# A row block fetched row by row from two hardware queues in a graph-convolution kernel

### What does this kernel compute?

```python
def _egnn_conv(x, src, dst, edge_attr, W_msg, W_edge, W_root, b):
    msg = x[src] @ W_msg + edge_attr @ W_edge          # x 6250x96, edge_attr 200000x32
    agg = jax.ops.segment_max(msg, dst, num_segments=x.shape[0])
    agg = jnp.where(jnp.isneginf(agg), 0.0, agg)
    return agg + x @ W_root + b
h = jnp.maximum(_layernorm(x, axis=-1), 0.0)
c1 = jax.nn.leaky_relu(_egnn_conv(h, src, dst, edge_attr, W1_msg, W1_edge, W1_root, b1))
c2 = jax.nn.leaky_relu(_egnn_conv(c1, src, dst, edge_attr, W2_msg, W2_edge, W2_root, b2))
return x + c2
```

### Which lines change?

The hot steps are now those of groups 0, 2, 4 and 5, so there are still four in a chunk. Step 3 of group 6 is no longer made by TensorE. In the second chunk of each round, and in the first chunk of a layer's first round, GpSimd gathers it. In the first chunk of every other round (27 per layer) it is fetched with 128 DMAs of one row (384 bytes) each: 80 from SyncE's queue, 48 from ScalarE's. The row numbers are loaded into registers from DRAM, 16 or 8 at a time. SyncE issues 48 rows in the second chunk of the round before, and 32 at the start of the chunk itself; ScalarE issues 8 rows behind each of six of its eight copies of a round. Both wait, before the first of them, for the maxima of that half to be stored. The loops over the rounds have their first and last round written out.

```diff
-HOT = {0: 3, 2: 3, 4: 3, 6: 3}
+HOT = {0: 3, 2: 3, 4: 3, 5: 3, 6: 3}
 HOTS = len(HOT)
+ROWWISE = 6
+HOT_GROUPS = [g for g in HOT if g != ROWWISE]
+BLOCKS = len(HOT_GROUPS)
+SYNC_ROWS = 80
+BATCH = 16
+SYNC_FETCHES = [(first, BATCH, first // BATCH) for first in range(0, SYNC_ROWS, BATCH)]
+SCALAR_FETCHES = [(first, BATCH // 2, (first - SYNC_ROWS) // BATCH) for first in range(SYNC_ROWS, P, BATCH // 2)]
...
+        def fetch_rows(eng, chunk, fetch, landed):
+
+            first, count, part = fetch
+            eng.nop(nofuse=True)
+            _, rows = nc.values_load_multi_w_load_instructions(
+                hot_src[bass.ds(chunk, 1), 0, BLOCKS * P + first:BLOCKS * P + first + count], engines=[eng.engine],
+                min_val=0, max_val=NODE_ROWS - 1,
+                skip_runtime_bounds_check_because="src holds node numbers, as for the indirect gathers")
+            for p, row in enumerate(rows, first):
+                eng.dma_start(ring_step(ROWWISE, HOT[ROWWISE])[p:p + 1, :], y_table[bass.ds(row, 1), :]
+                              ).then_inc(landed[part], 16)
...
             def edge_round(i, m):
                 for half in range(2):
+                    if half == 0 and not first_round(i):
+                        for fetch in SYNC_FETCHES[3:]:
+                            fetch_rows(sp, 2 * i, fetch, sync_rows_in)
                     sp.wait_ge(hot_tile_ready, 2 * m + half + 1)
                     load_hot(bass.ds(2 * i + half + 2, 1), half)
+                    if half == 1 and not last_round(i):
+                        sp.wait_ge(maxima_stored[0], 32 * (m + 1))
+                        sp.wait_ge(steps_done, CHUNK * (2 * m + 1) + 1)
+                        for fetch in SYNC_FETCHES[:3]:
+                            fetch_rows(sp, 2 * i + 2, fetch, sync_rows_in)
...
                             for j in range(GROUP):
-                                if HOT.get(g) == j:
+                                if g in HOT_GROUPS and HOT[g] == j:
+                                    continue
+                                if g == ROWWISE and HOT[g] == j and half == 0 and not first_round(i):
                                     continue
...
-                        for q in range(HOTS):
-                            hots = HOTS * (2 * m + half) + q + 1
+                        fetches = []
+                        if half == 0 and not first_round(i):
+                            fetches = [(2 * i, fetch) for fetch in SCALAR_FETCHES[4:]]
+                        if half == 1 and not last_round(i):
+                            fetches = [(2 * i + 2, fetch) for fetch in SCALAR_FETCHES[:4]]
+                        for q in range(BLOCKS):
+                            hots = BLOCKS * (2 * m + half) + q + 1
                             act.wait_ge(hot_ready, hots)
...
                             nc.scalar.copy(hot_parts[:, q, :], hot_bank(half, q)).then_inc(hot_copied, 1)
+                            if fetches:
+                                if half == 1 and q == 0:
+                                    act.wait_ge(maxima_stored[0], 32 * (m + 1))
+                                    act.wait_ge(steps_done, CHUNK * (2 * m + 1) + 1)
+                                fetch_rows(act, *fetches.pop(0), scalar_rows_in)
...
+                    if g == ROWWISE and half == 0:
+                        dve.wait_ge(gathered[slot], 16 * ((GROUP - 1) * (m + 1) + layer + 1))
+                        if not first_round(i):
+                            for landed in (*sync_rows_in, *scalar_rows_in):
+                                dve.wait_ge(landed, 16 * BATCH * (m - layer))
```

More of the change, by code:

```diff
@@ L98 @@
 EARLY_SIGNS = UNDER_SIGNS + EARLY_COLS - ROWS_UNDER
-assert HOTS * NODE_TILES * P // 2 <= ROWS_UNDER * SEARCH
+assert BLOCKS * NODE_TILES * P // 2 <= ROWS_UNDER * SEARCH
 LATE_SIGNS = EARLY_SIGNS + SEARCH_COLS - EARLY_COLS
@@ L142, in build @@
         rows_sb = search_space[:, :].rearrange("p (k c) -> p k c", c=SEARCH)
-        wide = search_space[:, 0:HOTS * NODE_TILES * P // 2].bitcast(bf16).rearrange(
+        wide = search_space[:, 0:BLOCKS * NODE_TILES * P // 2].bitcast(bf16).rearrange(
             "p (q k e) -> p q k e", k=NODE_TILES, e=P)
@@ L149, in build @@
         tile_row = sb("tile_row", [P, NODE_TILES], bf16)
-        hot_sb = sb("hot_sb", [P, 2, HOTS * P], i32)
-        hot_tile = sb("hot_tile", [P, 2, HOTS * P], bf16)
+        hot_sb = sb("hot_sb", [P, 2, BLOCKS * P], i32)
+        hot_tile = sb("hot_tile", [P, 2, BLOCKS * P], bf16)
         minus_base = sb("minus_base", [P, 1])
@@ L175, in build @@
         res = y_sb
-        hot_parts = y_and_h[:, :, :].rearrange("p a c -> p (a c)")[:, 0:HOTS * 3 * D].rearrange(
-            "p (q c) -> p q c", q=HOTS)
+        hot_parts = y_and_h[:, :, :].rearrange("p a c -> p (a c)")[:, 0:BLOCKS * 3 * D].rearrange(
+            "p (q c) -> p q c", q=BLOCKS)
         stats = sb("stats", [P, 4, NODE_TILES])
@@ L206, in hot_bank @@
         def hot_bank(half, q):
-            bank = 6 + (half * HOTS + q) % 2
+            bank = 6 + (half * BLOCKS + q) % 2
             return psum[:, 512 * bank:512 * bank + 3 * D]
         def hot_ids(half):
-            words = HOTS * P // 2
+            words = BLOCKS * P // 2
             return psum[:, 512 * HOT_TILE_BANK + half * words:512 * HOT_TILE_BANK + (half + 1) * words]
@@ L263, in build @@
         gathered = [sem(f"gathered{s}") for s in range(2 * CHUNK_GROUPS)]
+        sync_rows_in = [sem(f"sync_rows_in{b}") for b in range(SYNC_ROWS // BATCH)]
+        scalar_rows_in = [sem(f"scalar_rows_in{b}") for b in range((P - SYNC_ROWS) // BATCH)]
         edge_ready = sem("edge_ready")
@@ L297, in rounds, with first_round, last_round @@
         def rounds(eng, layer, body, after_first=None):
[L299 to L307, removed]
+            first = ROUNDS * layer
+            body(0, first)
+            if after_first:
+                after_first()
+            with eng.Fori(1, ROUNDS - 1) as i:
+                body(i, i + first)
+            body(ROUNDS - 1, first + ROUNDS - 1)
+        def first_round(i):
+            return isinstance(i, int) and i == 0
+        def last_round(i):
+            return isinstance(i, int) and i == ROUNDS - 1
+        def fetch_rows(eng, chunk, fetch, landed):
[8 more added lines that the diff above has]
+                              ).then_inc(landed[part], 16)
         def past(n):
@@ L349, in load_hot @@
             def load_hot(c, half):
-                sp.dma_start(hot_sb[:, half, :], hot_src[c, :, :].rearrange("a b c -> (a b) c")
-                             .to_broadcast((P, HOTS * P))).then_inc(hot_in[half], 16)
+                sp.dma_start(hot_sb[:, half, :], hot_src[c, :, 0:BLOCKS * P].rearrange("a b c -> (a b) c")
+                             .to_broadcast((P, BLOCKS * P))).then_inc(hot_in[half], 16)
             def load_edges(c, half):
@@ L493, in find_late_rows @@
                 pool.wait_ge(late_found, 2)
-                pool.wait_ge(hot_ready, HOTS * CHUNKS)
+                pool.wait_ge(hot_ready, BLOCKS * CHUNKS)
             def gather_late_rows(b):
@@ L679, in hot_round @@
                         if past(2 * m + half):
-                            act.wait_ge(onehot_ready, HOTS * (2 * m + half))
+                            act.wait_ge(onehot_ready, BLOCKS * (2 * m + half))
                         place_hot(1 - half)
-                        for q in range(HOTS):
-                            hots = HOTS * (2 * m + half) + q + 1
+                        fetches = []
[5 more added lines that the diff above has]
+                            hots = BLOCKS * (2 * m + half) + q + 1
                             act.wait_ge(hot_ready, hots)
-                            if past(hots - HOTS):
-                                act.wait_ge(hot_msg_ready, hots - HOTS)
+                            if past(hots - BLOCKS):
+                                act.wait_ge(hot_msg_ready, hots - BLOCKS)
                             nc.scalar.copy(hot_parts[:, q, :], hot_bank(half, q)).then_inc(hot_copied, 1)
+                            if fetches:
[3 more added lines that the diff above has]
+                                fetch_rows(act, *fetches.pop(0), scalar_rows_in)
                 rounds(act, layer, hot_round, count_other_rows if layer == 0 else None)
@@ L851, in edge_round @@
                         dve.wait_ge(cut_ready, 2 * m + half + 1)
-                        own_messages(m, half, 0)
-                        if 0 in HOT:
+                        own_messages(i, m, half, 0)
+                        if 0 in HOT_GROUPS:
                             hot_message(m, half, 0)
@@ L860, in edge_round @@
                             scan_step(m, half, g, 1)
-                            if g + 1 in HOT:
+                            if g + 1 in HOT_GROUPS:
                                 hot_message(m, half, g + 1)
@@ L864, in edge_round, with own_messages @@
```

(45 more changed lines are left out.)

### Where does the old version spend its time?

One profiled execution on the slowest core, in us unless ns is written; L12 is line 12 of the kernel. 1 busy time (PEld: TensorE's weight loads), 2 busy tenths in 40 slices (PEclk: granted clock), 3 DMA queues, 4 the chain that ended last, 5 costly groups with the idle time before them and its releaser, 6 DMA issues. The chain is left out here.

```text
span 3628.0 us, 69057 instructions
## 1 busy us (share of the span) xinstructions
PE 3350.9 (92%) x24911; PEld 2631.3 (73%) x24911; DVE 3093.1 (85%) x5372; ACT 361.7 (10%) x803; POOL 2716.4 (75%) x2866
## 2 busy tenths in 40 slices
PE   6999999999999999999599999999999999999980
PEld 5777777777777777777477777777777777777760
DVE  7998888888888888888668888888888888888882
ACT  7200000000000000000220000000000000000000
POOL 7777777777777777777767777777777777777775
PEclk7999999999999999999679999999999999999995
DMA  6333333333333333333323333333333333333333
GB/s 196 104 117 110 109 109 110 110 109 109 110 109 109 109 110 109 109 110 109 112 76 110 110 109 109 109 110 109 109 109 110 109 109 110 110 109 109 110 109 103
DMA packets 181539, 402.15 MB, mean 111 GB/s; under 512 B 70406, under 2 KB 76230, under 8 KB 181254
## 3 DMA queue, kind: packets, MB, share of 16 engines
q1 hardware_dynamic: 89030, 253.01, 18.4%
q0 software_dynamic: 92480, 148.78, 17.8%
HBM read 240.11 MB, written 161.46 MB: 111 GB/s over the span
## 5 line engine op out<-in xcount | busy, mean ns | idle before, releaser
L478 POOL DMA_INDIRECT ring<-y_table,meta_sb x2688 | 2553.4, 950 | 835.1 <-issue 816.9
L1078 PE MATMUL psum<-y_parts,search_space 128*128 128x288 bf16 x21952 | 2765.0, 286 | 7.7 <-DVE search_space L808 7.7
L1078 PEld LDWEIGHTS psum<-y_parts,search_space 128*128 128x128 bf16 x21952 | 2155.4, 99 | 528.4 <-DVE search_space L808 7.9
L808 DVE TENSOR_TENSOR search_space<-psum,tile_no 128x6272 bf16<-128x6272 bf16 x448 | 1530.7, 3417 | 4.9 <-ACT tile_no L700 4.8
L904 DVE SCALAR_TENSOR_TENSOR ring<-ring,cut 128x96 f32<-128x96 f32 x3135 | 991.0, 316 | 61.8
L879 DVE TENSOR_TENSOR ring<-ring,psum 128x288 f32<-128x288 f32 (+1 forms) x784 | 387.8, 495 | 339.0 <-DMA ring<-y_table,meta_sb 278.4
L1065 PE MATMUL psum<-w_edge_sb,ea 128*128 128x288 f32 (+1 forms) x1568 | 537.4, 450 | 97.1 <-DVE ring L879 94.2
L687 ACT COPY y_and_h<-psum 128x288 f32<-128x288 f32 x448 | 178.7, 399 | 3071.9 <-PE psum L1078 3059.3
L1065 PEld LDWEIGHTS psum<-w_edge_sb,ea 128*128 128x128 f32 x1568 | 259.5, 190 | 241.9 <-DVE ring L879 166.1
L886 DVE TENSOR_REDUCE ring<-y_and_h 128x96 f32<-128x288 f32 x448 | 213.6, 477 | 4.4 <-ACT y_and_h L687 4.3
L1074 PEld LDWEIGHTS psum<-w_edge_sb,ea 128*128 128x128 f32 x896 | 170.7, 191 | 48.4 <-ACT y_and_h L687 1.0
(11 more groups left out here) (87 smaller groups left out, 304.0 us busy)
## 6 DMA issues: line engine op xcount, KB each, us to landing
maxima<-ring SPq DMA_DIRECT2D x112, 960.0 KB, 3.8
ea<-ea_t SPq DMA_DIRECT2D x114, 448.0 KB
ring<-y_table,meta_sb POOLq DMA_INDIRECT x2688, 2.4
maxima<-ring SPq DMA_DIRECT2D x112, 384.0 KB, 2.3
hot_sb<-hot_src SPq DMA_DIRECT2D x114, 256.0 KB
y_table<-y_and_h SPq DMA_DIRECT2D x18, 240.0 KB, 2.6
meta_sb<-meta SPq DMA_DIRECT2D x114, 28.5 KB
rest<-x_rows SPq DMA_DIRECT2D x9, 240.0 KB, 3.5
```

The lines of the kernel that those rows point to most:

```text
L478: pool.indirect_dma_start(out=ring_step(slot, j), out_offset=None, in_=y_table[:, :], in_offset=bass.IndirectOffsetOnAxis(ap=meta_sb[:, ha ...
L808: nc.vector.tensor_tensor(wide[:, q, :, :], hot_ids(half).bitcast(bf16)[:, q * P:(q + 1) * P].unsqueeze(1).to_broadcast((P, NODE_TILES, P) ...
L1078: last = nc.tensor.matmul(hot_bank(half, q), wide[:, q, k, :], y_parts[:, k, :, :].rearrange("p s d -> p (s d)"), start=False, stop=k == N ...
```

### How fast was the old version?

| what | value |
|---|---|
| time, median of 3 executions | 3626.44 us (3621.6 to 3627.59) |
| profiled execution, its own time | 3629.85 us |
| profiled execution, span | 3628.0 us |
| mean granted TensorE clock | 0.967 |
| TensorE busy | 3350.9 us (92%) |
| VectorE busy | 3093.1 us (85%) |
| GpSimd busy | 2716.4 us (75%) |
| ScalarE busy | 361.7 us (10%) |
| DMA, mean over the span | 111 GB/s |

### What happened to the run time?

New time over old: 1.0727, so slower.

| | before | changed |
|---|---|---|
| time, median | 3626.77 us | 3890.37 us (3880.21 to 3896.85) |
| ratio | | 1.0727, 95% interval 1.0702 to 1.0753 |
| span of the profiled execution | 3628.0 us | 3878.3 us |
| mean granted TensorE clock | 0.967 | 0.940 |
| GpSimd busy | 2716.4 us | 2662.4 us |

The kernel became 264 us slower.

What follows compares the result with a forecast made beforehand. GpSimd's gathers were taken to bound the edge rounds at about 60 us each. Saving 54 x 1.26 = 68 us, less about 15 us for TensorE's small slack, gave 3574 us, between 3550 and 3665.

Steps and rivals of the forecast that it cites:

- What bounds the kernel, and the gain: Edge rounds: GpSimd's gathers, 1.26 us each, set the pace; one fewer in 54 rounds saves 68 us, most reaching the end.
- The 15 us taken off: Deducted from the 68 us because TensorE's slack is small and its hot products of groups 4 and 5 now adjoin.
- SyncE has room enough: SyncE's 80 rows take 43 us of a 60 us round, in two portions of 26 and 17 us.
- stores that come some microseconds later: SyncE's maxima stores, delayed some microseconds by its row fetches; GpSimd has most of a round of room for them.
- the estimate: Price of a SyncE row: two register-addressed issues start 0.54 us apart.
- The strongest counter-case: ScalarE rows cost 0.8 us or more, delaying PSUM copies; 3 us a round, ending near 3720 us; slower: 0.24.

### Why was the prediction wrong?

**What bounds the kernel, and the gain: right.** It was said that GpSimd sets the pace at 1.26 us a gather, and that one gather less in 54 rounds is worth 68 us, less 15 us for want of slack elsewhere. With the change made and no rows fetched the kernel took 3548.7 us beside 3622.0 us before: 73 us less, with rounds of 58.8 us, which is 47 gathers at the 1.25 us at which they follow each other in the rounds. The 15 us taken off were not needed. No run shows where the 5 us above the 68 come from.

**SyncE has room enough: wrong, and this is the step that failed.** The prediction priced SyncE's 80 rows at 43 us of a round of 60, compared that with the whole round, and charged nothing for it but stores that come some microseconds later. Three things were wrong in it.

- Register loads were left out on SyncE. The row numbers are read from DRAM into registers ahead of each 16 rows, 3.0 us each time (1.08 us for the array's address, 1.68 us for the 16 numbers, and what lies between), 15 us a round. A row itself was dearer in the estimate than in truth, 0.54 against 0.41 us, so the sum of rows and loads, 48 us, missed by only 5 us. Held against a round of 60 us, as the prediction did, 48 us would still have seemed to fit.
- The room isn't the round. The 48 rows may start only when the half's maxima are stored and VectorE has begun the next chunk, and the other 32 must have landed before VectorE can add up group 6 near the end of the chunk they belong to. Behind it VectorE still has the chunk's end and the next one's start to do. SyncE's row fetches, its other issues and this piece of VectorE stand one behind the other in a closed ring: 48.4 us of rows and loads, 3.8 us of stores and loads of the next chunk, 9.3 us from the last row's issue to SyncE's release, and under 1 us for the branch without its pause and the waits. Even so that is 62 us, above the 60 us of before and the 58.8 us of the kernel without rows.
- SyncE's loop stands still at its branch for 6.2 us a round in the first layer, while instructions are fetched, and for 0.2 us in the second. Nothing in the kernel before hints at it, as its SyncE loop had only 37 or 38 instructions a round, against 301. The Trainium skill, "Runtime: NRT & Kernel Launch", section "Instruction fetch mechanics", says that a taken branch to a target outside the window of two pages held forces a fetch before the engine goes on. The traces agree: 46 fetch packets in 640 us of the first layer, two of a round's five inside the pause, and none in the second layer. By the page's figure of 256 instructions a page, an estimate, a body of 301 lies in two or three pages depending on where it starts, and one of 241 in one or two.

**The strongest counter-case: the wrong engine.** It was said that a slower kernel would come from ScalarE, if a batch of 8 rows outlasted the gap between two copies. A batch with its load takes some 5 us and fits, or delays a copy so little that the slack covers it: with ScalarE's 48 rows alone the kernel took 3553.4 us, 4.7 us more than with none, and with SyncE's 80 rows alone it took 3874.4 us, nearly the 3890.4 us of the whole change.

**The main cause.** The kernel is slower because SyncE's 80 row fetches, with five register loads and a loop branch, form a ring with VectorE's end of chunk. Measured between SyncE's loads of the edge features, a round takes 68.0 us on the mean in the first layer and 62.8 us in the second, against 60.2 us before. Over 26 rounds of each layer that gives, as an estimate, 26 x (7.8 + 2.6) = 270 us; 264 us were measured. Two removals show the terms. With SyncE's rounds written out one behind the other, and so without the branch, the kernel took 3721.1 us: 105 us slower than the kernel before (3616.4 us beside it) in place of 264. With two register loads a round in place of five it took 3553.8 us, and 3549.0 us with the loop kept long and its pause still there: taking out three loads is enough to turn a loss of 264 us into a gain of about 68 us, for once the ring is no longer than GpSimd's 47 gathers hardly anything of it is seen. In those two kernels 48 of SyncE's 80 rows are the wrong ones, so they show the cause and are not a kernel to use. What sets whether the branch's target has to be fetched again was not tried. The length of the body alone does not: the second layer's loops, of 302 instructions in the changed kernel and 290 in the one with two loads and a long loop, run without a pause, while the first layer's, of 301 and 289, pause.

### What carries over to other kernels?

Before work goes to an engine that looks idle, write down what releases its first instruction and who waits for its last: if both are the same engine, its time adds to that engine's, and its share of the round alone doesn't tell whether it fits. Count what an issuing engine does besides the DMAs, register loads above all, and read as many numbers with one load as registers allow. In a loop that has grown long, look for idle time put down to "issue" at the branch, and for packets in the instruction queue.

### What did the runs show of the hardware?

- A load of registers from DRAM cost SyncE 1.7 us for 16 numbers and ScalarE 0.90 us for 8, and each has a load of the array's address before it, 1.0 to 1.1 us. The Trainium skill, "DMA: Bandwidth & Descriptors", section "Latency and other measured facts", states a floor of about 600 ns for such a load; the loads here are all above it, which agrees.
- A one-row DMA with a computed address takes 0.41 us of SyncE's time, 0.23 us of it the DMA instruction; with an address at hand it is 0.36 us. The landing of the last one took 1.46 us.
- A SyncE loop of 301 instructions a round paused 6.2 us at its branch back in the first layer, and one of 302 paused 0.2 us in the second. Written out with no branch, the same work drew 21 packets of instructions in 640 us and had no such pause.
- TensorE's granted clock was 1.00, its level of 2.4 GHz, while it waited for VectorE's late sums, and the mean of the 12 us behind that wait was 0.72, so part of them ran at 1.2 GHz. The view by windows of the changed kernel (stretch, its length, TensorE busy, granted clock, DMA share, GB/s):

```profile
1254.60:1259.60 5.00, 0.98 (x5) 1.00 0.21 43
1260.00:1272.00 12.00, 9.93 (x55) 0.72 0.68 221
1272.00:1290.00 18.00, 16.53 (x125) 1.00 0.21 42
```
